# Two decoder layers on 8 cores: fill matmuls between the first jobs, the first pieces split in halves, the last norm worked tile by tile

**Trace summary.** How to read it: one execution, slowest core, us unless ns; L and a number is a source line. 1 busy time by engine, 2 the same in 40 slices (tenths; PEclk the granted TensorE clock), 3 DMA queues, 4 the chain that set the end, 5 groups by cost and what they waited for, 6 DMA issues and landing times.

```text
span 456.6 us, 9242 instructions; the slowest of 8 cores (453.5 to 456.6 us)
## 1 busy us (share of the span) xinstructions
PE 438.1 (96%) x3352; PEld 414.8 (91%) x3352; DVE 300.1 (66%) x698; ACT 283.1 (62%) x721; POOL 144.9 (32%) x171
## 2 busy tenths in 40 slices
PE   6889999999999999999999999999999999999991
PEld 6889999999898999999999999999989989899880
DVE  1488586556776787778798859877996644114217
ACT  3568667457566587777768767778697753322220
POOL 5352202000232634331350433504455256112002
PEclk9899999999999999999999999999999999999997
DMA  7824311700122263715570646035653350000001
GB/s 212 294 95 146 133 48 46 245 11 1 47 93 93 67 165 116 177 57 140 149 185 3 147 149 179 2 106 130 153 173 118 133 184 1 1 0 1 11 37 46
DMA packets 18028, 46.75 MB, mean 102 GB/s; under 512 B 2752, under 2 KB 3520, under 8 KB 17984
## 3 DMA queue, kind: packets, MB, share of 16 engines
q1 hardware_dynamic: 17984, 46.17, 34.7%
HBM read 32.53 MB, written 1.05 MB: 74 GB/s over the span
## 4 chain that ended last, share of the span: by engine, by line
PE 90%; DVE 3%; DMA 2%; ACT 1%; POOL 1%; issue 1%; SPq 0%; DVEq 0%; ACTq 0%
PE job L271 48%; PE out L271 15%; PE probsT L624 9%; PE scores L271 5%; PE probsT L271 5%; PE scores L749 3%; PE scores L727 3%; PE job L624 3%; DMA rows_sb<-in_acts 2%; ACT probs L883 1%; POOL rtmp L288 1%; ACT region L819 0%; DVE region L932 0%; DVE ntmp L284 0%; SPq L549 0%
## 5 line engine op out<-in xcount | busy, mean ns | idle before, releaser
L271 PE MATMUL job<-region,ring 128*128 128x256 f32 x960 | 127.4, 287 | 4.6 <-DVE region L935 2.5
L271 PEld LDWEIGHTS job<-region,ring 128*128 128x128 f32 x960 | 120.3, 193 | 6.6 <-issue 5.2
L271 PE MATMUL out<-pT_hi,region 128*128 128x256 f32 x384 | 85.9, 290 | 0.0
L935 POOL TENSOR_TENSOR ring<-stage,ring 128x1024 fp32r<-128x1024 f32 x26 | 62.1, 2396 | 66.6 <-ACT ring L821 66.6
L1117 DVE TENSOR_TENSOR pT_lo<-probsT,pT_hi 128x512 fp32r<-128x512 f32 x96 | 65.3, 688 | 25.6 <-ACT pT_hi L892 24.9
L892 ACT ACTIVATE pT_hi<-probsT 128x512 fp32r<-128x512 f32 x96 | 57.1, 603 | 34.2 <-PE probsT L624 22.6
L271 PEld LDWEIGHTS out<-pT_hi,region 128*128 128x128 f32 x384 | 65.3, 189 | 0.9
L883 ACT ACTIVATE probs<-scores,neg_max 128x256 f32<-128x256 f32 x128 | 59.7, 480 | 8.3 <-DVE neg_max L1104 7.9
L624 PE MATMUL probsT<-ident,probs 128*128 128x128 f32 x384 | 55.9, 272 | 0.0
L271 PE MATMUL out<-pT_lo,region 128*128 128x256 f32 x192 | 53.9, 281 | 0.0
L1104 DVE CUSTOM_DVE_ANT_0 scores<-scores,mask_add 128x256 f32<-128x256 f32 x128 | 51.4, 447 | 2.5 <-PE scores L749 2.5
(11 more groups left out here) (129 smaller groups left out, 717.1 us busy)
## 6 DMA issues: line engine op xcount, KB each, us to landing
stage<-in_w SPq DMA_DIRECT2D x47, 512.0 KB, 4.0
pack<-nat SPq DMA_DIRECT2D x96, 128.0 KB, 2.3
rows_sb<-in_rows SPq DMA_DIRECT2D x3, 768.0 KB, 8.4
stage<-in_acts SPq DMA_DIRECT2D x4, 512.0 KB, 6.2
rows_sb<-in_acts SPq DMA_DIRECT2D x2, 512.0 KB, 11.9
x<-in_x SPq DMA_DIRECT2D x2, 512.0 KB, 11.5
out<-x SPq DMA_DIRECT2D x4, 256.0 KB, 2.3
rows_sb<-in_w SPq DMA_DIRECT2D x1, 512.0 KB, 13.2
```

The costliest lines, as they stand in the source:

```text
L271: mm = pe.matmul(out, lhs[a], rhs[b], start=first and n == 0, stop=last and n == 2)
L935: ins = eng.tensor_tensor(lo, raw, hi, ALU.subtract)
```

**Old kernel.**

- median of 3 runs: 458.16 us (457.88 to 459.11)
- the profiled execution's own time: 458.43 us
- span of its slowest core, the one shown: 456.6 us (all cores 453.5 to 456.6)
- PE (TensorE matmul) busy: 438.1 us, 96%
- DVE (VectorE) busy: 300.1 us, 66%
- ACT (ScalarE) busy: 283.1 us, 62%
- POOL (GpSimd) busy: 144.9 us, 32%
- PE busy from 40 to 430 us: 388.9 of 390 us
- PE busy from 0 to 30 us: 23.9 of 30 us
- PE busy from 445 us to the end: 1.4 of 12 us

**Task.**

```python
# x, ctx: (16, 256, 512) float32; 16 heads
def L0(x, ctx):                                       # head width 64
    normed = x * rsqrt(mean(x * x, -1) + 1e-6) * norm_w
    q, k, v = split(normed @ wq), split(ctx @ wk), split(ctx @ wv)
    return x + merge(softmax(q @ k.T) @ v) @ wo

def mha(a, b, mask, w):                               # head width 32
    q, k, v = (split(t @ w_t.T + b_t) for t, w_t, b_t in ...)
    s = where(mask == 0, -1e9, q @ k.T / sqrt(32))
    return merge(softmax(s) @ v) @ w.o.T + b_o

def L1(x, ctx):
    x = layernorm(x + mha(x, x, tgt_mask, sa)) * g1 + b1
    x = layernorm(x + mha(x, ctx, src_mask, ca)) * g2 + b2
    h = relu(x @ w1.T + c1)                           # 512 -> 2048
    return layernorm(x + h @ w2.T + c2) * g3 + b3     # the last norm

out = L1(L0(x, ctx), ctx)
```

**Patch.** Four new unread groups of six matmuls (`f0` to `f3`) stand in the plan. The first four pieces are rounded and subtracted in halves, each half with its own count, and the first two or three jobs wait for the first half and, before their third chunk, for the second. `k0`'s low part moves from GpSimd to VectorE. The loads of `x` move behind `v0` and behind the eighth piece. In the last norm the two tiles go one after the other: the products of the last two groups are ordered so that tile 0 is complete before the last 12 matmuls; the root is ScalarE's Sqrt, followed by a reciprocal and one Newton step; tile 0 is scaled by ScalarE and finished by GpSimd, tile 1 stays on VectorE. The order of PLAN is laid anew all through; its first and last lines are shown.

```diff
+NSPLIT = 4
+FILL = 6
+FIRST_LOADS = "p0 p1 p2 cols p3 p4 x0 p5 p6 p7 x1"
...
 PLAN = """
-k0a +k0 *cT0 +q0 *xT0 *v0 k0b q0a sumsq0 q0b v0a *xT1 *k1 rms0 *cT1 v0b
+f0 *k0 *cT0 k0a +q0 *xT0 *v0 k0b f1 sumsq0 f2 q0a q0b v0a *xT1 v0b *cT1
 s0
-s1 q1a q1b e0 sumsq1 k1a e1 k1b *v1
-s2 t0 t1
-s3 *k2 *q1 e2 v1a v1b e3 k2a a0 a1 inv0 t2 t3
+s1 f3 *k1 rms0 e0 rms1 q1a e1 q1b k1a t0 k1b
+s2 sumsq1 t1
+s3 v1a *q1 *v1 v1b k2a a0 e2 inv0 a1 e3 t2
...
-y11 h13a h13b ln4.scale
-y12 h14a h14b h15a h15b ln5.stats ln5.center
-y13 ln5.rsqrt
+y11 h14b
+y12
+y13 h15a h15b ln5.stats ln5.center ln5.rsqrt
 y14
 y15 ln5.scale
 """
...
 # SyncE: the first loads
-            for p in range(2):
-                load_piece(p)
-            sp.dma_start(cols_sb[:, :], cols).then_inc(s_cols, 16)
-            for p in range(2, 4):
-                load_piece(p)
-            sp.dma_start(X[0][:, :, :], x_v[0]).then_inc(s_x[0], 16)
...
+            for load in FIRST_LOADS.split():
+                if load == "cols":
+                    sp.dma_start(cols_sb[:, :], cols).then_inc(s_cols, 16)
+                elif load[0] == "x":
+                    b = int(load[1:])
+                    sp.dma_start(X[b][:, :, :], x_v[b]).then_inc(s_x[b], 16)
+                else:
+                    load_piece(int(load[1:]))
...
 # TensorE
+            def fill(n):
+                for _ in range(FILL):
+                    if n % 2:
+                        pe.matmul(out_ps[1][:, 0:P], ident[:, :].bitcast(F32R), ident[:, :].bitcast(F32R),
+                                  start=True, stop=True)
+                    else:
+                        transposes(out_ps[1], [ident[:, :]])
...
+                if n == 2 * NG - 2:
+                    ffn_tile(n, 0)
+                elif n == 2 * NG - 1:
+                    ffn_tile(n, 0)
+                    for m in (n - 1, n):
+                        ffn_tile(m, 1)
+                else:
+                    for t in range(TB):
+                        ffn_tile(n, t)
...
 # ScalarE: piece_hi
+                    if name in SPLIT:
+                        act.activation(hi[:, 0:PIECE // 2], raw[:, 0:PIECE // 2], ACT.Copy).then_inc(s_whi, 1)
+                    rest = slice(PIECE // 2 if name in SPLIT else 0, PIECE)
+                    ins = act.activation(hi[:, rest], raw[:, rest], ACT.Copy)
...
+            def last_roots(k):
+                act.activation(root[:, TB:TB + 1], ident[:, 0:1], ACT.Sqrt)
+                for t in range(TB):
+                    act.wait_ge(s_last, t * (LAST_OPS + 1) + 1)
+                    act.activation(root[:, t:t + 1], ve[:, t:t + 1], ACT.Sqrt, scale=-2.0).then_inc(s_sqrt, 1)
+                    if t == 0:
+                        act.wait_ge(s_last, LAST_OPS + 1)
+                        y = X[ln_batch(k)][:, 0, :]
+                        act.activation(y, y, ACT.Identity, bias=shift[:, 0:1], scale=rs[:, 0:1]).then_inc(s_normed, 1)
...
 # GpSimd
+            def finish_first_tile(k):
...
+                pool.tensor_tensor(y, y, ln_row(k, 1), ALU.mult).then_inc(s_last_gain, 1)
+                pool.wait_ge(s_last_gain, 1)
+                pool.tensor_tensor(y, y, ln_row(k, 2), ALU.add).then_inc(s_last_shift, 1)
...
 # VectorE
+            def last_norm(k):
...
+                for t in range(TB):
+                    y = X[ln_batch(k)][:, t, :]
+                    add_ffn(ln_batch(k), t)
+                    dve.bn_stats(stats[:, t, :], y).then_inc(s_bn, 1)
+                    dve.wait_ge(s_bn, TB * k + t + 1)
+                    dve.bn_aggr(mv[:, t, :], stats[:, t, :]).then_inc(s_stats, 1)
+                    dve.wait_ge(s_stats, k + t + 1)
+                    chain = chain_on(dve, s_last, t * (LAST_OPS + 1))
+                    v, r, h = ve[:, t:t + 1], rs[:, t:t + 1], ntmp[:, t:t + 1]
+                    chain(dve.tensor_scalar(v, mv[:, t, 1:2], LN_EPS, -0.5, ALU.add, ALU.mult))
+                    if t == TB - 1:
+                        dve.scalar_tensor_tensor(out=y, in0=y, scalar=mv[:, t, 0:1], in1=ln_row(k, 1),
+                                                 op0=ALU.subtract, op1=ALU.mult).then_inc(s_center, 1)
+                    dve.wait_ge(s_sqrt, t + 1)
+                    chain(dve.reciprocal(r, root[:, t:t + 1]))
+                    chain(dve.scalar_tensor_tensor(out=h, in0=r, scalar=r, in1=v, op0=ALU.mult, op1=ALU.mult))
+                    chain(dve.scalar_tensor_tensor(out=r, in0=h, scalar=1.5, in1=r, op0=ALU.add, op1=ALU.mult))
+                    if t == 0:
+                        dve.scalar_tensor_tensor(out=shift[:, 0:1], in0=mv[:, 0, 0:1], scalar=-1.0, in1=r,
+                                                 op0=ALU.mult, op1=ALU.mult).then_inc(s_last, 1)
+                dve.wait_ge(s_center, k + 1)
+                dve.scalar_tensor_tensor(out=y, in0=y, scalar=r, in1=ln_row(k, 2),
+                                         op0=ALU.mult, op1=ALU.add).then_inc(s_fin, 1)
```

More of the change, by code:

```diff
@@ L109 @@
[L109 to L140, removed]
@@ L190 @@
-y11 h13a h13b ln4.scale
-y12 h14a h14b h15a h15b ln5.stats ln5.center
-y13 ln5.rsqrt
+s1 f3 *k1 rms0 e0 rms1 q1a e1 q1b k1a t0 k1b
+s2 sumsq1 t1
+s3 v1a *q1 *v1 v1b k2a a0 e2 inv0 a1 e3 t2
+s4
+s5 *v2 t3 k2b e4 *k2 a2 q2a e5 t4 q2b rep0 +wo1 nv0 a3
+s6 t5
+s7 a4 *wo0 e6 e7 k3a out0 k3b v2a v2b rep1
+s8 inv1 t6
+s9 e8 wo0.0 q3a +q2 e9 a5 +q3 rep2 t7 q3b
+s10 v3a t8 a6 e10 a7 v3b
+s11 nv1 t9 t10 a8 wo0.1 k4a e11 *v3 out1 k4b q4a
+s12 inv2
+s13 e12 q4b wo1.0 e13 a9 t11 q5a a10 t12
+s14 q5b wo1.1 a11 +k3 nv2 rep3 e14 e15
@@ new lines @@
+s15 a12 v4a v4b t13 rep4
+s16 t14 k5a out2 inv3 a13 e16 t15
+s17 a14 t16 k5b a15 wo2.0
+s18 k6a
+s19 e17 +wo2 e18 a16 e19 k6b nv3 t17
+s20 wo2.1 +k4 t18
+s21 e20 a17 out3 q6a t19 e21 q6b inv4 e22 a18
+s22 a19
+s23 v5a v5b t20 t21 e23 wo3.0 wo3.1 a20 *q4 nv4 q7a t22 inv5
+s24 q7b
+s25 e24 a21 e25 v6a a22 out4 t23 rep5 +wo3 v6b
+s26 k7a k7b +v4 wo4.0 t24 nv5 e26 t25 a23 wo4.1 out5 v7a a24
+s27 zero0.0 *q5 e27 v7b e28 wo5.0
+s28 wo5.1 a25 rep6
+s29 inv6 t26 e29 sa0.0 sa0.1 t27 a26
+s30 q8a
+s31 *v5 q8b k8a zero0.1 mask.sa0 k8b nv6 t28 e30 t29 rep7 a27 v8a out6 v8b +k5 a28 wo6.0
@@ new lines @@
+s32 e31 +cT2.0 a29 t30 t31 e32
+s33 inv7 +wo4 wo6.1 q9a zero1.0
+s34 e33 q9b
+s35 e34 a30 nv7 t32 e35 a31
+s36 k9a out7 e36
+s37 t33 t34 a32 zero1.1 res.sa0 e37 k9b wo7.0
+s38 a33
+s39 wo7.1 t35 e38 e39 t36 inv8 v9a res.sa1 a34
+s40 v9b sa1.0 e40
+s41 t37 rep8 a35 a36
+s42 sa1.1 e41 t38 t39 e42 a37 q10a +wo5 q10b
+s43 t40 nv8
+s44 a38 t41 a39 e43 out8 k10a e44 k10b a40
+s45
+s46 t42 e45 t43 a41 wo8.0 +q6 wo8.1
+s47 e46 t44 a42 inv9 e47 v10a t45 a43 mask.sa1
+s48
+s49 +v6 v10b rep9 k11a a44 +k6 t46 e48 k11b a45 t47 e49 t48 a46 nv9
@@ new lines @@
+s50 t49 a47 out9 e50
+s51 q11a q11b a48 wo9.0
+s52
+s53 e51 t50 wo9.1 v11a ln0.stats
+s54 a49 +q7 e52 e53 t51 e54
+s55 t52 inv10 a50 e55 ln0.center ln0.rsqrt v11b
+s56 ln0.scale t53 e56 a51
+s57 k12a a52 t54 k12b ca0.0 a53 t55
+s58 e57 a54 t56 nv10
+s59 ca0.1 e58 a55 t57 a56
+s60 out10 e59 t58 e60 q12a q12b a57
+s61
+s62 *k7 v12a rep10 e61 t59 e62 v12b a58 t60
+s63 mask.ca0 wo10.0 e63
+s64 res.ca0 wo10.1 +wo6 a59 e64 t61 +v7 rep11
+s65 q13a inv11 q13b
+s66 a60 t62 e65 k13a t63 e66 a61
+s67 k13b t64 nv11 a62
@@ new lines @@
+s68 a63 v13a e67 out11 t65 a64 e68
+s69 v13b t66 wo11.0
+s70 wo11.1 a65 a66 ln1.stats
+s71 e69 +cT2.1 t67 t68 k14a e70 ln1.center ln1.rsqrt a67
+s72 e71 t69 ln1.scale e72 k14b a68 t70 a69
+s73 rep12 ca1.0
+s74 inv12 t71 e73 ca1.1 +w1.0 a70 v14a res.ca1 e74 t72 t73
+s75 a71 v14b nv12
+s76 e75 a72 t74 out12 e76 q14a q14b
+s77 a73 +wo7 t75 a74 e77 wo12.0
+s78 t76
+s79 mask.ca1 a75 e78 wo12.1 a76 inv13
+s80 e79 t77 q15a e80
+s81 t78 a77
+s82 *w2.0 e81 t79 q15b e82 a78
+s83 t80 nv13 a79 e83
+s84 k15a out13 k15b t81 rep13 a80
@@ new lines @@
+s85 e84 +w2.1 wo13.0
+s86 wo13.1 ln2.stats e85 t82 a81 t83 v15a
+s87 ln2.center ln2.rsqrt a82 rep14 e86 +w1.2 t84
+s88 e87 t85 a83 ln2.scale e88
+s89 t86 +w1.1 inv14 a84 v15b res.ffn0 e89
+s90 t87 a85 ffn0.0 t88 a86
+s91 e90 ffn0.1 e91 a87 t89 a88
+s92 t90 nv14 h0a +w2.2 e92 t91 out14
+s93 a89 h0b +w1.3 rep15 a90
+s94 a91 t92 e93 e94 wo14.0 h1a
+s95 t93 a92 h1b a93 h2a t94 e95 +w1.5 inv15 h2b *w2.3 wo14.1 *w2.6 t95 a94 *w2.5
+y0
+y1 nv15 h3a a95 +w1.4 out15 h3b
+y2 wo15.0 +w2.7 wo15.1
+y3 *w2.4 h4a ln3.stats ln3.center h4b *w1.6 +w1.7 ln3.rsqrt h5a h5b
@@ L193 @@
+y4 ln3.scale h6a h6b h7a h7b
+y5 res.ffn1 ffn1.0
+y6 ffn1.1
+y7 h8a h8b h9a h9b h10a h10b
+y8 ln4.stats h11a h11b
+y9
+y10 h12a h12b h13a ln4.center ln4.rsqrt h13b h14a ln4.scale
+y11 h14b
+y12
+y13 h15a h15b ln5.stats ln5.center ln5.rsqrt
 y14
@@ L245, with hi_count, lo_count @@
 DVE_LO = {entry(token)[1] for token in PLAN.split() if token[0] == "*"}
-LN_DVE = 5
-def lo_count(name):
+LN_LAST = 5
+LAST_OPS = 4
+SPLIT = set(PIECES[:NSPLIT])
+def hi_count(p, half):
+    return sum(2 if x in SPLIT else 1 for x in PIECES[:p]) + (half + 1 if PIECES[p] in SPLIT else 1)
+def lo_count(name, half=1):
```

(118 more changed lines are left out.)

98 lines of the change are left out of this document (9 added, 89 removed).

**Estimate beforehand.** TensorE is busy 388.9 of 390 us from 40 to 430 us, so only start and end can win: 458.2 - 2.5 (start) - 4.6 (end), middle 0, = 451.1 us; predicted 451.0 us, range 449.0 to 454.3.

**Effect.** The edit saved 1.1% of the run time.

The kernel after takes 453.46 us (median of three runs; 453.42 to 453.61), the kernel before 458.52 us beside it: a ratio of 0.9891 with a 95% interval of 0.9871 to 0.9910, or 5.0 us less.

The account below looks back on a forecast made before the run.

Parts of the forecast that it names:

- The start: Ahead of TensorE's full stretch: halves, k0's low part off GpSimd and fills win 2.5 us of some 5 us lost.
- The clock: At the queries' 24 matmuls, granted clock 0.66 after idle time: fills hold the clock and give back up to 1.5 us.
- The end: Last norm behind TensorE's stretch: tile 1's chain takes some 4.2 us in place of 9.0; 4.6 us won.
- a late start of 0.25: In the last norm, tile 0 loses about 0.25 us to VectorE's start on tile 1.
- The middle: TensorE's full stretch: same matmuls and no room, so the new order counts 0.
- The named danger: In the full stretch: new waits of over 8 us, such as attention products waiting for low parts, give about 460 us.

**Why the prediction was right or wrong.**

The forecast was 451.0 us, 449.0 to 454.3, and faster; measured were 453.5 us, inside the range but 2.5 us above its likeliest value. The gain is 5.0 us and not the 7.1 us of its sum (2.5 us at the start, 4.6 us at the end).

**Main cause.** The start brings 3.0 us and the last norm the rest. With the last norm and its products put back as they were the kernel took 455.08 us: 3.0 us less than the kernel before beside it, and 1.6 us (by the medians) or 1.9 us (by the ratios to before) more than the kernel after. Within the start, the halves carry the most: with the first four pieces rounded whole again the kernel took 455.37 us, 1.9 to 2.1 us more. With neither halves nor fills it was still 2.7 us faster than before; beyond the last norm's share some 0.8 to 1.1 us are left for the order of the first jobs, k0's low part on VectorE and the moved loads, which were not taken apart. So against the forecast 0.5 us were won at the start and 2.7 to 3.0 us lost at the end; the one error hid a little of the other.

**The start, foreseen at 2.5 us: mostly for the reason given, and 0.5 us too small.** Idle time before the keys' and the queries' jobs, 2.51 and 1.77 us on the core shown, is gone there, and the queries' 24 matmuls take 3.18 us in place of 4.60. The forecast read one core. In the kernel before, five of eight cores ran one of these two jobs slowly, in the kernel after none. It pays on the cores that were late: cores 0 and 4, which had no slow job and ended their last matmul at 443.8 and 443.2 us, end it at 444.0 and 443.5 us; core 7 goes from 446.4 to 442.5 us. The metric takes the slowest core, so at the start the change works by making the cores alike: their spans lay between 453.5 and 456.6 us and lie between 450.3 and 451.7 us.

**The clock, foreseen as up to 1.5 us from the fills: the size per core was right, the credit was not.** A job of 24 matmuls takes 3.1 us at the upper level of the clock (2.4 GHz) and 4.60 us where the clock is at the lower one (1.2 GHz) for some 3 us of it. Without the fills alone the kernel took 453.95 us, which is 0.5 us more with overlapping intervals; two of eight cores then had the slow job in the execution that was traced. Without the halves alone, fills kept, two cores had a slow job too, on one of them behind 2.78 us of idle time that the fills did not reach; with neither it was six. So each of the two makes slow jobs rarer, and on these few executions only both together brought none. The four fills also cost 3.3 us of TensorE on every core, in part idle time: cores on which the clock held without them ended as early as 449.9 us. That the fills steady the single runs is not shown: the kernel after spread over 0.2 us and that without fills over 1.8 us, but with all fills and the old order in the middle three runs took 453.35 to 453.76 us and one took 455.10 us, with the mean clock of one core down to 0.991.

**The end, foreseen at 4.6 us: wrong, and the step that failed.** It took VectorE's 445.15 to 454.16 us, 9.0 us, as the work behind the last matmul, with 445.05 us as that matmul's end. The rows on TensorE have the last matmul at 445.99 us, so it ended at 446.38 us; VectorE's start at 445.15 us was released by the end of tile 0's products, six matmuls earlier. The kernel before already did tile 0's sum and most of its statistics under the matmuls of tile 1, and 7.8 us stood behind them, not 9.0. The table had said so: TensorE was busy for 1.4 us behind 445 us. Two more terms were missing:

- The work behind the last matmul takes 5.3 us and not the forecast 4.45 (4.2 and a late start of 0.25; that start was right, 0.27 us). VectorE's centring and one operation on a single column were 0.30 and 0.81 us longer than their lengths elsewhere, the second one ending within 0.02 us of GpSimd's product for tile 0. The forecast had put the same stall of the kernel before (1.20 us) among the savings. So 7.8 - 5.3 = 2.5 us was won behind the last matmul.
- TensorE waits 1.0 us for the last hidden low part, since 6 of the 12 matmuls that covered its making now come later. With the products in their old order the wait is gone, yet the kernel took 454.2 us and not less, since VectorE then reaches tile 1 only 1.7 us after the last matmul. It is the price of the tile order and not a slip.

2.5 less 1.0 is 1.5 us, close to the difference to the kernel with the old last norm (1.6 us).

**The middle, foreseen at 0: right.** With the old order behind the sixth head the kernel took 453.75 us, 0.3 us more with overlapping intervals. The named danger, new waits of over 8 us, did not come; TensorE's idle time from 100 to 430 us is 1.44 us on the core shown, 1.15 us before.

**What to carry to other kernels.**

Before counting what stands behind the last matmul, find that matmul in its own engine's timeline; a dependent engine's first start only tells when the first count came, and what it does under the remaining matmuls costs nothing. Where all cores do the same work and the slowest sets the time, look at the start on each core, and count how many lose their clock: splitting the first loads' preparation in halves was worth 2 us here, since the second job started earlier on every core and none was left with a slow one, while a remedy that leaves one slow core hardly moves the time. When work is moved from one engine to a second to run beside it, ask which operations of the first will be held up while the second runs, and when products are reordered, what they had been covering.

**What the runs showed of the hardware.**

**The clock fell after idle time on some cores and not on others, with no order in the lengths seen.** Without the fills, core 0 idled 2.57 us before the queries' job and ran it in 3.18 us, core 4 idled 1.76 us and ran it in 4.61 us. With neither halves nor fills the keys' job was slow on cores 0 and 6 (4.60 us) and on core 3, the queries' on cores 1 and 4 (4.60 us) and core 7 (5.46 us), while cores 2 and 5 had no slow job behind gaps of 3.04 and 2.80 us. The clock need not fall in the gap itself: on core 7 of the kernel before it was at 1.00 through 1.77 us of idle time and the first 0.7 us of the job behind it. The Trainium skill, "TensorE: Matmul & The Clock Gate", Part 1, says that the clock gate's measure of activity runs freely and isn't started by the kernel, so that the point of change varies; rows in which the longer gap cost nothing agree with this, but no run here tests it.

**Small VectorE operations with two tensors in SBUF stalled until a GpSimd product ended.** In the kernel before, a product on two columns took 1.20 us and ended at 451.74 us, beside a GpSimd product from 450.46 to 451.72 us:

```profile
450.46 1.26 POOL L1002 TENSOR_TENSOR x<-x,rows_sb 128x512 f32<-128x512 f32 x1
450.54 1.20 DVE L284 TENSOR_TENSOR ntmp<-ntmp,ve 128x2 f32<-128x2 f32 x1
```

In the kernel after one on a single column took 1.03 us and ended at 448.28 us, GpSimd's at 448.26 us; with the products in their old order they ended at 449.00 and 448.98 us. Both stalls are there on all eight cores (1.20 to 1.21 us before, 1.02 to 1.03 us after). A reciprocal with one tensor took its 0.15 us while the same GpSimd product ran. The Trainium skill, "GPSIMD Engine Reference", section 1 "Specifications", says that GpSimd shares SBUF interfaces with VectorE and contends with its instructions that have two SBUF inputs; the traces agree in all four places. They also bound it: in the kernel before, small operations with two tensors at 449.76, 449.95 and 450.15 us took their 0.16 us while GpSimd ran an operation with one tensor (448.47 to 450.38 us). No run here took GpSimd's work away, so that the stall would vanish then was not shown.
